# Two attentions: the order of maxima, scores and mixing, and causal scores on 128 rows

**Profiler page.** One profiled execution on the slowest core, in us unless ns is written; L12 is line 12 of the kernel. 1 busy time (PEld: TensorE's weight loads), 2 busy tenths in 40 slices (PEclk: granted clock), 3 DMA queues, 4 the chain that ended last, 5 costly groups with the idle time before them and its releaser, 6 DMA issues. The chain is left out here.

```text
span 1600.8 us, 32192 instructions; the slowest of 8 cores (1593.2 to 1600.8 us)
## 1 busy us (share of the span) xinstructions
PE 1431.8 (89%) x12213; PEld 932.2 (58%) x12213; DVE 1182.8 (74%) x1780; ACT 958.1 (60%) x1797; POOL 863.4 (54%) x474
## 2 busy tenths in 40 slices
PE   7999999757899999999999999999999779999954
PEld 5433333236677777777777777777777644444432
DVE  3767775079999999999999999999999524322135
ACT  4455656336677777777777777777777421222312
POOL 2325330058887888788878888887777120000001
PEclk7589999568999999999999999999999965555555
DMA  2000000052343445444444544544344300000000
GB/s 53 1 0 1 1 1 1 10 142 67 94 117 91 102 100 126 105 93 119 85 94 93 125 96 96 114 121 84 80 80 86 61 20 0 0 1 0 0 1 7
DMA packets 222888, 98.86 MB, mean 62 GB/s; under 512 B 206560, under 2 KB 209248, under 8 KB 222608
## 3 DMA queue, kind: packets, MB, share of 16 engines
q1 hardware_dynamic: 222112, 96.02, 26.6%
q0 software_dynamic: 192, 0.59, 0.2%
q10 hardware_dynamic: 432, 0.20, 0.0%
HBM read 71.21 MB, written 25.56 MB: 60 GB/s over the span
## 5 line engine op out<-in xcount | busy, mean ns | idle before, releaser
L279 ACT ACTIVATE att_PT<-att_pS 128x512 f32<-128x512 f32 (+3 forms) x384 | 192.1, 546 | 256.1 <-PE att_pS L253 150.4
L310 DVE TENSOR_REDUCE att_neg_wide<-att_pM 128x1 f32<-128x1024 f32 (+3 forms) x192 | 205.8, 1089 | 172.4 <-PE att_pM L190 107.3
L1527 POOL TENSOR_TENSOR lt_rn<-lt_ssg,lt_mhalf 128x16 f32<-128x16 f32 x96 | 279.2, 2909 | 26.1 <-DVE lt_ssg L1627 20.8
L1535 POOL TENSOR_TENSOR lw_rot_c<-lw_qn,lt_tab_g 128x1024 f32<-128x1024 f32 x96 | 228.5, 2380 | 83.3 <-DVE lw_qn L1634 71.1
L1634 DVE TENSOR_TENSOR lw_qn<-lt_raw,lt_rn 128x1024 f32<-128x1024 f32 x96 | 189.8, 1977 | 7.7 <-POOL lt_rn L1527 7.7
L250 PE MATMUL att_pS<-att_QS,att_KS 26*128 26x512 f32 (+3 forms) x384 | 159.4, 574 | 5.6 <-ACT att_PT L279 5.6
L1205 PE MATMUL lt_pP<-lw_w_hi,lt_x_hi 128*128 128x512 f32 x288 | 144.6, 502 | 17.8 <-ACT lt_sq L1385 7.3
L1383 ACT ACTIVATE lt_raw<-lt_pP 128x512 f32<-128x512 f32 x192 | 117.5, 612 | 60.1 <-PE lt_pP L1207 56.2
L1645 DVE TENSOR_TENSOR lt_rot_s<-lw_qn,lt_tab_g 128x512 f32<-128x512 f32 x192 | 147.1, 807 | 0.8
L187 PE MATMUL att_pM<-att_KS,att_QZ 128*128 128x512 f32 (+1 forms) x296 | 134.6, 530 | 5.0 <-DVE att_neg_wide L310 4.4
L299 POOL CAST att_QZ<-att_QS 24x512 fp32r<-24x512 f32 x40 | 24.3, 607 | 200.2 <-DVE att_neg_wide L310 156.1
(11 more groups left out here) (298 smaller groups left out, 2888.6 us busy)
## 6 DMA issues: line engine op xcount, KB each, us to landing
lw_v_blk<-lt_v SPq DMA_DIRECT2D x384, 128.0 KB, 4.0
lt_v<-lt_v_sb SPq DMA_DIRECT2D x48, 512.0 KB, 4.8
lw_stage<-l_wqkv SPq DMA_DIRECT2D x30, 256.0 KB, 3.6
lw_w_o<-l_wo SPq DMA_DIRECT2D x6, 512.0 KB, 5.3
lw_w<-l_w SPq DMA_DIRECT2D x6, 341.0 KB, 4.8
lw_w<-l_w SPq DMA_DIRECT2D x6, 192.0 KB, 5.2
lw_qn<-l_wqkv SPq DMA_DIRECT2D x4, 256.0 KB, 5.2
lw_rotary<-c_rotary SPq DMA_DIRECT2D x1, 1024.0 KB, 10.0
```

Of the source, the lines that this page charges most:

```text
L279: act.activation(A.PT[:, GRP * (i % 2) + h, c0:CH], A.pS[s % 3][:, c0:CH], ACT.Exp).then_inc(A.exps, 1)
L310: dve.tensor_reduce(heads[:, n % 2, qt, j, STACK:STACK + 1], A.pM[at % 2][:, :, :].rearrange("p k n -> p (k n)")[:, 0:width], AX.X, ALU.ma ...
L1527: pool.tensor_tensor(rn[:, side], ssg[:, side], mhalf[:, :].to_broadcast([P, LH]), ALU.pow).then_inc(rn_ready, 1)
L1535: pool.tensor_tensor(rot_c[:, side], qn[:, side], bcast_mid(tab_g[:, 0, side, :], LH), ALU.mult).then_inc(rot_c_ready, 1)
```

**Old kernel.**

| quantity | value |
|---|---|
| time, median of 3 runs | 1610.31 us |
| time of the profiled execution | 1602.59 us |
| span of the profiled execution, slowest core | 1600.8 us |
| TensorE busy | 1431.8 us (89%) |
| VectorE busy | 1182.8 us (74%) |
| ScalarE busy | 958.1 us (60%) |
| GpSimd busy | 863.4 us (54%) |
| mean granted TensorE clock, cores 0 to 7 | 0.858 to 0.868 |
| attention 1, scores | first at 66.9 us |
| causal attention, scores with covers | 1343 to 1529 us |

**Task.**

```python
# attention 1
attn = jnp.einsum('bqhd,bkhd->bhqk', qf, kf)
attn = jax.nn.softmax(attn, axis=-1)
z = jnp.einsum('bhqk,bkhd->bqhd', attn, vf)
...
# causal attention: one key and value head for all 16 query heads
att = jnp.einsum('bthd,bsd->bhts', q, k) * scale
causal = jnp.tril(jnp.ones((Tlen, Tlen), dtype=bool))
att = jnp.where(causal[None, None], att, -jnp.inf)
```

**Patch.** In attention 1 the order of the units is 0, 2, 1, 3, and within a tile of keys four pieces of maxima come first, then two scores, the mixing of the tile before, and two scores. In the causal attention QZ has three buffers, step 0 is also copied to it, the turn adds the shift to QZ (four operations on 32 rows) instead of QS (one on 128), and the scores read QZ and all 128 rows of KS. Two causal scores are followed by their two covers; two pieces of maxima precede the first pair and one follows it.

```diff
--- before.py
+++ after.py
@@ -95,11 +95,14 @@
         A.qblocks, A.kgroups, A.kheads = (1, 1, 1) if causal else (TOK // CH, NGRP, HEADS)
         A.steps = [(qb, g) for qb in range(A.qblocks) for g in range(NGRP)]
         A.first_col = [kt // 2 * P if causal else 0 for kt in range(QT)]
-        A.units = [(j, qt, 2 * (qt + 1) * P if causal else SEQ) for qt in range(CH // P) for j in (2, 0, 3, 1)]
+        A.units = [(j, qt, 2 * (qt + 1) * P if causal else SEQ) for qt in range(CH // P) for j in (0, 2, 1, 3)]
+        A.apart_heads = range(GRP)
+        A.apart_buffers = 3 if causal else 2
+        A.apart_first = 0 if causal else 1
         A.plan()
         A.QS = sb("QS", [P, NGRP, A.qblocks * CH], F32R)
         A.KS = sb("KS", [P, A.kgroups, SEQ], F32R)
-        A.QZ = sb("QZ", [P, 2, GRP, CH], F32R)
+        A.QZ = sb("QZ", [P, A.apart_buffers, len(A.apart_heads), CH], F32R)
         A.VS = sb("VS", [P, QT, A.kheads, 32])
         A.PT = sb("PT", [P, 8, CH])
         A.neg_wide = sb("neg_wide", [P, 2, CH // P, P])
@@ -170,16 +173,17 @@
             if kind == "max":
                 qb, g = A.steps[n]
                 j, qt, width = A.units[u]
-                if n == 0:
+                apart = n > 0 and j in A.apart_heads
+                if not apart:
                     rows = slice(32 * j, 32 * j + STACK)
                     queries = A.QS[rows, g, A.q_cols(qb, qt)]
                 else:
                     rows = slice(0, P)
-                    queries = A.QZ[:, n % 2, j, qt * P:(qt + 1) * P]
+                    queries = A.QZ[:, n % A.apart_buffers, j, qt * P:(qt + 1) * P]
                 if u == 0:
                     pe.wait_ge(stacked, stacks_of(qb, g))
                     if n > 0:
-                        pe.wait_ge(A.apart, GRP * n)
+                        pe.wait_ge(A.apart, len(A.apart_heads) * (n + 1 - A.apart_first))
                 free(at)
                 for k in range(A.pieces(u)):
                     w = min(CH, width - k * CH)
@@ -220,10 +224,9 @@
     def pe_steps(A, pe, ring):
         per_tile = sum(A.pieces(u) for u in range(len(A.units))) // QT
 
-        def beside(k):
-            if k % 2 == 0:
-                for _ in range(per_tile * (k + 2) // GRP - per_tile * k // GRP):
-                    next(ring, None)
+        def beside(pieces):
+            for _ in range(pieces):
+                next(ring, None)
 
         for n, (qb, g) in enumerate(A.steps):
             kg = min(g, A.kgroups - 1)
@@ -239,22 +242,41 @@
                                    A.PT[:, GRP * (i % 2) + j, c0:CH], start=(i == 0), stop=(i == QT - 1))
                 mm.then_inc(A.pv_done, 1)
 
+            def score(i, h):
+                c0 = A.first_col[i]
+                s = GRP * (n * QT + i) + h
+                if s > 2:
+                    pe.wait_ge(A.exps, s - 2)
+                if A.causal:
+                    rows, queries = slice(0, P), A.QZ[:, n % A.apart_buffers, h, c0:CH]
+                else:
+                    rows = slice(32 * h, 32 * h + STACK + SHIFT)
+                    queries = A.QS[rows, g, qb * CH + c0:(qb + 1) * CH]
+                mm = pe.matmul(A.pS[s % 3][:, c0:CH], A.KS[rows, kg, i * P:(i + 1) * P], queries, start=True, stop=not A.causal)
+                if not A.causal:
+                    mm.then_inc(A.scores, 1)
+
+            def cover(i, h):
+                c0 = A.first_col[i]
+                s = GRP * (n * QT + i) + h
+                pe.matmul(A.pS[s % 3][:, c0:c0 + P], A.ident_b[:, :], A.mask[:, 0, i % 2 * P:(i % 2 + 1) * P],
+                          start=False, stop=True).then_inc(A.scores, 1)
+
             for i in range(QT):
-                c0 = A.first_col[i]
-                for h in range(GRP):
-                    beside(h)
-                    s = GRP * (n * QT + i) + h
-                    rows = slice(32 * h, 32 * h + STACK + SHIFT)
-                    if s > 2:
-                        pe.wait_ge(A.exps, s - 2)
-                    mm = pe.matmul(A.pS[s % 3][:, c0:CH], A.KS[rows, kg, i * P:(i + 1) * P],
-                                   A.QS[rows, g, qb * CH + c0:(qb + 1) * CH], start=True, stop=not A.causal)
-                    if A.causal:
-                        mm = pe.matmul(A.pS[s % 3][:, c0:c0 + P], A.ident_b[:, :], A.mask[:, 0, i % 2 * P:(i % 2 + 1) * P],
-                                       start=False, stop=True)
-                    mm.then_inc(A.scores, 1)
+                beside(2 if A.causal else 4)
+                score(i, 0)
+                score(i, 1)
+                if A.causal:
+                    cover(i, 0)
+                    cover(i, 1)
+                beside(per_tile - (2 if A.causal else 4))
                 if i > 0:
                     mix(i - 1)
+                score(i, 2)
+                score(i, 3)
+                if A.causal:
+                    cover(i, 2)
+                    cover(i, 3)
             mix(QT - 1)
         for _ in ring:
             pass
@@ -292,12 +314,14 @@
 
         qb, g = A.steps[n]
         pool.wait_ge(stacked, stacks_of(qb, g))
-        if n > 2:
+        if A.causal and n > 2:
+            pool.wait_ge(A.scores, GRP * QT * (n - 2))
+        elif n > 2:
             pool.wait_ge(A.ring_read, A.at_of["max", n - 2, len(A.units) - 1] + 1)
-        for j in range(GRP):
-            rows = slice(32 * j, 32 * j + STACK)
-            pool.tensor_copy(A.QZ[rows, n % 2, j], A.QS[rows, g, A.q_cols(qb)]).then_inc(A.apart, 1)
-        pool.wait_ge(A.apart, GRP * n)
+        for j in A.apart_heads:
+            rows = slice(32 * j, 32 * j + 32)
+            pool.tensor_copy(A.QZ[rows, n % A.apart_buffers, j], A.QS[rows, g, A.q_cols(qb)]).then_inc(A.apart, 1)
+        pool.wait_ge(A.apart, len(A.apart_heads) * (n + 1 - A.apart_first))
 
 
 
@@ -320,9 +344,16 @@
                                       ALU.subtract).then_inc(A.neg_ready, 1)
             elif kind == "turn":
                 qb, g = A.steps[n]
-                stack = A.QS[:, g, A.q_cols(qb)]
                 dve.wait_ge(A.ring_filled, at + 1)
-                dve.tensor_tensor(stack, stack, A.slot(at), ALU.add).then_inc(A.ring_read, 1)
+                if A.causal:
+                    for j in range(GRP):
+                        rows = slice(32 * j, 32 * j + 32)
+                        stack = A.QZ[rows, n % A.apart_buffers, j]
+                        mm = dve.tensor_tensor(stack, stack, A.slot(at)[rows, :], ALU.add)
+                    mm.then_inc(A.ring_read, 1)
+                else:
+                    stack = A.QS[:, g, A.q_cols(qb)]
+                    dve.tensor_tensor(stack, stack, A.slot(at), ALU.add).then_inc(A.ring_read, 1)
             elif kind == "rows":
                 qb, g = A.steps[n]
                 z = A.slot(at).rearrange("p (t j r) -> p t j r", j=GRP, r=32)
@@ -853,7 +884,7 @@
             pool.wait_ge(own_parts, 2)
             pool.tensor_tensor(XQ[:, :], part[:, 0], part[:, 1], ALU.add).then_inc(own_ready, 1)
             pool.wait_ge(own_ready, 1)
-            for n in range(1, len(A.steps)):
+            for n in range(len(A.steps)):
                 A.pool_apart(pool, n, stacked, lambda qb, g: 3 + g)
```

**After the run.** New time over old: 0.9456, so faster.

The kernel after takes 1521.76 us (median, 1515.86 to 1529.31 us, four runs) against 1612.8 us for the kernel before in the same comparison. The ratio is 0.9456, with a 95% interval of 0.9388 to 0.9524: it is faster by 5.4%. In some runs the cores of one die show a lower granted clock and the run is longer (1668.05 us once before the change); such runs count in the medians and ranges here, and the ratios leave them out.

What follows compares the result with a forecast made beforehand. The prediction took TensorE to bound both attentions, at half clock in the causal one. From 1610 us it took 90 us for the causal attention and 5 us for attention 1: 1515 us, range 1490 to 1575 us.

Steps and rivals of the forecast that it cites:

- The total: Whole kernel: 1610 us less 90 us in the causal attention and 5 us in attention 1, giving 1515 us.
- The clock rises because scores and maxima together put more work on 128 rows: Causal attention: columns crossing 128 rows roughly double, so clock 1.00 from some 15 us after the first score; -90 us, gaps included.
- Without the clock only 25 us would be saved: Causal attention at clock 0.50: pairing scores and covers closes most of the 0.30 us gaps, about -25 us, kernel about 1580 us.
- Three tiles slow, 21 at 2.9 us, 8 at 2.2 us, and 5 us for the turn: Causal stage: 12 us of slow tiles, 79 us for the other tiles, about 5 us for the turn; 96 us instead of 186.
- In attention 1 the new order has as many changes between padded and 26-row operands, so it saves only 5 us: Attention 1, tile of 3.33 us: merging the maxima saves little beyond a few waits, -5 us.
- The way to no gain: Clock stays low (-25 us), attention 1 waits 0.8 us on each of 56 tiles (+45 us): 1630 us; within 2% given 0.06.

**Why the prediction was right.**

The main cause of the gain is the TensorE clock in the causal attention. Before, it stood at 0.50 (1.2 GHz) through the whole stage, though TensorE was busy for 20.00 of 20 us; after, it goes to 1.00 (2.4 GHz) within 5 us of the first score, and the second step takes 24.7 us instead of 51.7 us. The causal scores span 94.2 us instead of 185.1 us on core 1: they gave 90.9 us, and as other stretches took back a little, that core's span fell by 88.8 us. The second cause, mixed with the first, is that the gaps between scores and covers (the bf16 matmuls that add the mask) close: at the same half clock, two scores of 512 columns with their covers took 1.20 us instead of 1.71 us.

- **The total.** 1515 us was predicted, from 90 us less in the causal attention and 5 us less in attention 1. 1521.76 us was measured. The 90 us were 90.9 us; the 5 us did not come.
- **The clock rises because scores and maxima together put more work on 128 rows.** It rose. That scores on 128 rows are needed for it, as the prediction's wording suggests, is wrong: with the new order alone and scores on 26 rows the clock also rose on every core, and the kernel took 1535.2 us, against 1516.63 us with the 128 rows alone. The maxima on 128 rows carry part of it: with the new order but maxima on 24 rows, the clock stayed at 0.50 on six cores and the scores took 156.0 us. With scores on 128 rows in the old order and maxima on 24 it went up and down, 120.3 to 131.9 us. In all of these TensorE was busy nearly all the time while the clock was low. Rows and packing come together in most of these kernels, but neither decides alone. A step at 0.50 took 47.1 us with 128-row scores and narrow maxima, and the clock then rose; it took 41.9 us with the new order and narrow maxima, and the clock stayed low, though this one is the better packed. And with the same rows as before the change, the new order was enough for the rise. So what was seen to matter is how much of the work runs on 128 rows and how closely it follows; either half of the causal change was enough.
- **Without the clock only 25 us would be saved.** No run had the whole change at half clock, so this term is open. It was more likely too small: the first pairs of scores in the stage, at 0.50 in both kernels, went from 1.71 to 1.20 us with their covers, 0.51 us less, which over 64 pairs would be some 33 us (an estimate, from one pair). The prediction gave the order as the reason, yet the rows did more: with 128-row scores in the old order the pair took 1.34 us. With the new order and scores on 26 rows one step at 0.50 took 37.8 us instead of 49.2 us, mostly because two neighbouring scores of different heads ran side by side: two took the 0.58 us that one had taken. The prediction did not count on that, and scores on 128 rows give it up. The total did not suffer, since this term was contained in the 90 us: at full clock, with scores on 128 rows, a step took 24.8 us in the old order and 24.7 us in the new one.
- **Three tiles slow, 21 at 2.9 us, 8 at 2.2 us, and 5 us for the turn.** The sum of 96 us met the measured 94.2 us, but not by its terms, and that they cancel is luck: from the first score to the last turn it was 70.0 us instead of 78 us, and behind it 24.2 us instead of 18 us. The clock rose within 5 us, not 15 us. A tile at full clock took 24.7 / 8 = 3.1 us. The last eight tiles took 24.2 / 8 = 3.0 us each instead of 2.2 us: the clock fell to 0.50 for 7 us when the maxima had ended, and scores and mixing waited for exponentials (TensorE was busy for 20.57 of 24 us). The four additions of a turn (on VectorE, which put the maxima into the operands of the next scores) took 2.8 us together, and TensorE waited 2.62 us for the first turn, ahead of the first score, and 1.0 to 1.1 us for each of the other three.
- **In attention 1 the new order has as many changes between padded and 26-row operands, so it saves only 5 us.** This step failed. The cost does not go by the number of changes but by the number of runs of maxima: a run of two took 0.66 us and a run of four 1.13 us, where their columns at 2.4 GHz are 0.43 and 0.85 us, while a pair of scores took 0.43 us, whether maxima or mixing came behind it. There are two such runs in a tile before and one after, and a tile went from 3.33 to 2.98 us, 0.20 us of it by this and 0.14 us by a wait in the second pair of scores that is gone. What the prediction left out of its 5 us is the border between steps: there the last mixing waits 1.17 us for exponentials, a score 0.73 us for another, and the maxima 0.77 and 0.88 us for VectorE. TensorE's idle time in a step rose from 0.78 to 3.56 us, which is as much as eight tiles save, and a step at full clock took 29.1 us instead of 28.7 us. With the change in attention 1 alone, two runs took 1613.52 and 1627.85 us, where six of seven runs of the kernel before took 1601.43 to 1611.19 us; it brought no gain and probably a small loss.
- **The way to no gain.** It needed the clock to stay low and 0.8 us of waits in each of 56 tiles. The waits exist, but four times a step (3.56 us of idle time in all) and not in each tile.

The Trainium skill, "TensorE: Matmul & The Clock Gate", Part 1, says that "the default state is throttled, and activity releases the throttle", and describes that activity as how busy the engine is. Busy time as the profile counts it does not decide here: the window with 20.00 us busy of 20 stayed at 0.50. The same engine rose to 1.00 with more of its work on 128 rows, or with the same work packed more closely, and there the measurement decides.

**What to carry to other kernels.**

Where TensorE is busy all the time and its granted clock is still 0.50, look at how many rows its operands have, and how closely its matmuls follow each other, before counting instructions: work on zero-padded 128 rows that looks wasted may pay with a clock that doubles. Judge a reordering by whole steps with their borders, not by a steady tile: 0.35 us saved on each tile was given back in waits around each step's border. Small matmuls of different row groups that stand side by side in the program may cost one instead of two: two scores of 26 rows and 256 columns took the 0.58 us of one. And ask of each half of a change whether it alone is enough, since two halves that reach the same state do not add up.

**What was not expected of the hardware.**

- The clock state in the causal stage was near a border. In runs of the kernel before without a profile, a single core took 1551.8, 1553.0, 1554.5 or 1566.9 us at a mean granted clock of 0.884 to 0.897, where the others took about 1590 to 1609 us at 0.85 to 0.87. That this is the same rise of the clock is likely, but no profile shows it. The kernel's time did not profit, as it is that of the slowest core.
- The same program rose at different moments on different cores: with the new order alone in the causal attention the clock was 1.00 from 8 us after the first score on cores 0 and 1, from 12 us on core 2 and from 22 us on core 3.
- With the new order in attention 1, short drops of the clock to 0.50 became common: between 85 and 270 us every core shows one to four of them after, and before only core 1 shows one. On core 5 after, steps of 30.7 and 30.8 us with such a drop stand beside steps of 29.1 us without. What sets them off stays open; the waits at the borders are a candidate that no run tested.
- The granted clock of 0.81 did not come to a whole die: with the change in attention 1 alone, cores 2 and 3 showed it in stretches between 19 and 179 us, and cores 0 and 1 only from 1247 us on.
